# Distance tiles of a graph layer: from one 128-row matmul each to pairs on two 32-row groups

**Profiler page.** How to read it: one execution, slowest core, us unless ns; L and a number is a source line. 1 busy time by engine, 2 the same in 40 slices (tenths; PEclk the granted TensorE clock), 3 DMA queues, 4 the chain that set the end, 5 groups by cost and what they waited for, 6 DMA issues and landing times.

```text
span 2395.5 us, 41551 instructions
## 1 busy us (share of the span) xinstructions
PE 2304.4 (96%) x15188; PEld 1505.2 (63%) x15188; DVE 1422.3 (59%) x3077; ACT 874.8 (37%) x1538; POOL 537.1 (22%) x481
## 2 busy tenths in 40 slices
PE   6599999999999999999999999999999999999998
PEld 5475665747566485765747566574756647576673
DVE  6874664638467374745637465563846637474653
ACT  4342433324243332433334243332424333243431
POOL 1031221303122131311303122130312213131220
PEclk9799999999999999999999999999999999999998
DMA  5220211202121030211202021120211103021110
GB/s 194 88 61 27 67 58 45 71 11 88 36 63 62 11 98 18 85 40 46 71 18 93 23 73 53 44 72 18 85 33 63 62 11 98 18 85 40 38 51 27
DMA packets 68824, 134.53 MB, mean 56 GB/s; under 512 B 8438, under 2 KB 12150, under 8 KB 68598
## 3 DMA queue, kind: packets, MB, share of 16 engines
q1 hardware_dynamic: 65958, 128.96, 16.9%
q10 hardware_dynamic: 2640, 2.62, 0.3%
HBM read 114.32 MB, written 17.24 MB: 55 GB/s over the span
## 4 chain that ended last, share of the span: by engine, by line
issue 66%; POOL 18%; PE 11%; DVE 3%; ACT 1%; DMA 1%; POOLq 0%; SPq 0%; DVEq 0%; ACTq 0%
POOL a_lo L821 11%; PE ps L1413 4%; PE ps L1268 4%; POOL m_lo L817 3%; POOL a_hi L828 3%; PE ps L1361 2%; POOL rstd L811 1%; PE ps L508 0%; DVE w_lo L374 0%; PE ps L522 0%; PE ps L1346 0%; POOLq L820 0%; DMA w_raw<-in_weights 0%; DVE w_raw L388 0%; PE ps L557 0%
## 5 line engine op out<-in xcount | busy, mean ns | idle before, releaser
L1413 PE MATMUL ps<-seq_hi,w_hi 128*128 128x256 f16 (+1 forms) x2560 | 699.2, 273 | 0.2
L1413 PE MATMUL ps<-seq_hi,w_lo 128*128 128x256 f16 (+1 forms) x2560 | 698.3, 273 | 0.0
L1413 PE MATMUL ps<-seq_lo,w_hi 128*128 128x256 f16 (+1 forms) x2560 | 698.1, 273 | 0.0
L821 POOL TENSOR_TENSOR a_lo<-E,a_hi 128x512 f16<-128x512 f32 x256 | 310.4, 1215 | 697.6 <-ACT a_hi L886 697.4
L879 ACT ACTIVATE E<-ps,nsq 128x512 f32<-128x512 f32 x256 | 176.1, 688 | 484.3 <-PE ps L1346 348.6
L1094 DVE SCALAR_TENSOR_TENSOR E<-E,adj 128x512 f32<-128x512 f32 x256 | 203.6, 805 | 226.2 <-ACT E L879 226.0
L1413 PEld LDWEIGHTS ps<-seq_lo,w_hi 128*128 128x128 f16 x2560 | 250.2, 98 | 71.6
L828 POOL TENSOR_TENSOR a_hi<-h_hi,a_lo 128x512 f32<-128x512 f16 x64 | 85.7, 1339 | 930.9 <-ACT a_lo L947 930.9
L1413 PEld LDWEIGHTS ps<-seq_hi,w_hi 128*128 128x128 f16 x2560 | 249.4, 97 | 47.3 <-issue 2.1
L1413 PEld LDWEIGHTS ps<-seq_hi,w_lo 128*128 128x128 f16 x2560 | 249.1, 97 | 32.3
L1233 DVE SCALAR_TENSOR_TENSOR a_lo<-ps,a_lo 128x512 f32<-128x512 f32 x64 | 44.3, 692 | 372.5 <-PE ps L1268 369.2
(11 more groups left out here) (189 smaller groups left out, 3729.4 us busy)
## 6 DMA issues: line engine op xcount, KB each, us to landing
adj<-in_adj_t SPq DMA_DIRECT2D x256, 256.0 KB, 2.7
xrow<-in_x SPq DMA_DIRECT2D x16, 512.0 KB
tr<-in_x SPq DMA_DIRECT2D x32, 256.0 KB, 2.7
out<-c2f SPq DMA_DIRECT2D x32, 256.0 KB, 2.1
out<-tr SPq DMA_DIRECT2D x32, 256.0 KB, 2.4
xrow<-in_x SPq DMA_DIRECT2D x16, 484.0 KB
c2f<-in_x SPq DMA_DIRECT2D x32, 242.0 KB
w_raw<-in_weights SPq DMA_DIRECT2D x8, 512.0 KB, 4.8
```

Of the source, the lines that this page charges most:

```text
L821: nc.gpsimd.tensor_tensor(a_lo[:, j % T], E[:, j % 2], a_hi[:, j % T], ALU.subtract).then_inc(pool_alo, 1)
L1413: ins = nc.tensor.matmul(ps[:, bank, at:at + width], w[:, col:col + P], v[:, k, s, a:a + width], start=(k == 0 and a == 0 and i == 0), sto ...
```

**Timings so far.**

- time, median of 3 (us): 2395.57 (2393.6 to 2396.79)
- span of the profiled execution (us): 2395.5
- PE busy: 2304.4 us, 96%
- DVE busy: 1422.3 us, 59%
- ACT busy: 874.8 us, 37%
- POOL busy: 537.1 us, 22%
- granted TensorE clock, most of the span: 0.9 or more of full speed
- distance matmuls: 256
- transposes of the stacked rows: 256

**Task.**

```python
h = jnp.maximum(_layernorm(x, axis=-1), 0.0)
...
s = h @ w_se.T + b_se                                  # (16, 1024, 3)
sq = jnp.sum(s * s, axis=-1)
dist = sq[:, :, None] + sq[:, None, :] - 2.0 * jnp.einsum('bnd,bmd->bnm', s, s)
A = jnp.exp(-dist) * mask                              # mask is the adjacency, (16, 1024, 1024)
x_nmp = jnp.einsum('bnm,bmd->bnd', A, msg)
...                                                    # beside it: two convolutions, then a GRU over both
```

**Patch.** The 24 rows are written twice into the stacked buffers, at columns 0 and 32, so that after the transpose they stand on partitions 0 to 23 and 32 to 55. The VectorE copies carry twice the elements. A call of `distances` now issues two matmuls, for pieces j and j + 1, into the two PSUM banks: the first reads partitions 0 to 23, the second 32 to 55. It is called for even j only, at the place of the even piece. It waits for the exponentials of both preceding pieces.

```diff
+GROUP = 32
@@ VectorE, stacking of the parts
+                rs, ls = (buf[:].rearrange("p t (g c) -> p t g c", c=GROUP)[:, :, 0:2] for buf in (RS, LS))
                 for k, (left, right) in enumerate(PAIRS):
                     if first(b) and left == 0:
-                        nc.vector.memset(LS[:, :, 4 * k + 3:4 * k + 4], -1.0)
-                    nc.vector.tensor_copy(RS[:, :, 4 * k:4 * k + 4], parts[right][:])
-                    ins = nc.vector.tensor_scalar(LS[:, :, 4 * k:4 * k + 3], parts[left][:, :, 0:3], 2.0, None, ALU.mult)
+                        nc.vector.memset(ls[:, :, :, 4 * k + 3:4 * k + 4], -1.0)
+                    nc.vector.tensor_copy(rs[:, :, :, 4 * k:4 * k + 4], parts[right][:].unsqueeze(2).to_broadcast([P, T, 2, 4]))
+                    ins = nc.vector.tensor_scalar(ls[:, :, :, 4 * k:4 * k + 3],
+                                                  parts[left][:, :, 0:3].unsqueeze(2).to_broadcast([P, T, 2, 3]), 2.0, None, ALU.mult)
                 ins.then_inc(stack_done, 1)
@@ TensorE, distances(j)
                     if j >= 2:
-                        pe.wait_ge(act_exp, PIECES * b + j - 1)
-                    nc.tensor.matmul(ps[:, BANK_DIST[j % 2], :], LT[:, t * P:(t + 1) * P], RT[:, h * HALF:(h + 1) * HALF],
-                                     start=True, stop=True).then_inc(pe_dist, 1)
+                        pe.wait_ge(act_exp, PIECES * b + j)
+                    for i in range(2):
+                        rows = slice(GROUP * i, GROUP * i + 4 * len(PAIRS))
+                        nc.tensor.matmul(ps[:, BANK_DIST[i], :], LT[rows, (t + i) * P:(t + i + 1) * P],
+                                         RT[rows, h * HALF:(h + 1) * HALF], start=True, stop=True).then_inc(pe_dist, 1)
@@ TensorE, places between the convolution's steps
                 for t in range(T):
-                    between.setdefault((0, 22 + 7 * t), []).append(lambda t=t: distances(t))
                     between.setdefault((1, 3 + 9 * t), []).append(lambda t=t: passing(t))
-                    between.setdefault((1, 4 + 9 * t), []).append(lambda t=t: distances(T + t))
+                    if t % 2 == 0:
+                        between.setdefault((0, 22 + 7 * t), []).append(lambda t=t: distances(t))
+                        between.setdefault((1, 4 + 9 * t), []).append(lambda t=t: distances(T + t))
```

**Forecast.** TensorE was taken to bound the kernel where the change acts. Stall 0.85, VectorE 0.2 and five pairs' net switch cost made 1.25 us a batch, 20 us over 16, shaded to 17: 2413 us, range 2394 to 2432.

**After the run.** The kernel now needs 0.63% more time.

| | before | after |
|---|---|---|
| time, median (us) | 2395.44 (2393.6 to 2396.79) | 2411.76 (2411.43 to 2412.13) |
| span of the profiled execution (us) | 2395.5 | 2410.3 |
| PE busy (us) | 2304.4 | 2303.3 |

The changed kernel takes 1.0063 times as long (95% interval 1.005 to 1.0076), 16.3 us more.

A forecast was written before the change was run, and what follows sets the result against it.

The forecast's parts named there:

- TensorE is the bound: At the distance matmuls among gapless convolution matmuls: whatever a pair saves or costs on TensorE goes into the end time in full.
- The stall: First half of each batch: pairs wait for exponentials held by GpSimd; pair 6 and 7 comes 0.85 us late.
- VectorE's copies: VectorE's additions for writing the rows twice were called small and given 0.2 us a batch.
- The switch between 128 rows and the row groups: At each pair TensorE changes to 32-row groups and back; 0.25 us a pair, an estimate no row shows directly.
- The saving: The two distance matmuls of a pair run side by side: 0.21 us in place of 0.42, 27 us over 128 pairs.
- The sum: Per batch 0.85 + 0.2 + 5 x (0.25 - 0.21) = 1.25 us; over 16 batches 20 us, shaded to 17.
- The other side: Free switching and no stalled pair keep the whole 27 us, giving 2368 us; faster by over 0.2% had chance 0.12.

**Why the prediction was right, and which terms were off.**

The main cause of the 16.3 us is a stall of TensorE of 1.1 us a batch on average (0.9 to 1.5), in each of 16 batches. Distances issued in pairs wait for the exponentials of both pieces of the pair before, and in the first half of a batch the newer of the two is late. PE's idle time for ScalarE at the distance matmul went from nothing to 15.5 us. With the two pairs concerned issued four convolution steps later, and nothing else altered, the kernel took 2397.44 us where the kernel before took 2398.08 on the same chip: the loss was gone. With the pairs on all 128 rows, without any row group, it stayed (17.5 us above before). The prediction was 2413 us in a range of 2394 to 2432; 2411.76 was measured. Its mechanism held; three of its terms were off in size and partly made up for one another.

- **TensorE is the bound, so what a pair costs there goes into the end in full.** It held: 256 single matmuls that each cost 0.20 us more made the kernel 52 us slower.
- **The stall.** The step was that ScalarE's exponentials are held by GpSimd and not by TensorE, while the new wait ties TensorE to them. It held: the exponentials of pieces 3 and 5 wait for GpSimd before and after. GpSimd is the last link only: the lateness begins on VectorE, which multiplied the first two pieces 3.3 us after their exponentials had ended (857.55 against 854.22). The prediction put the pair of pieces 6 and 7 at 0.85 us late, and 0.2 us more for VectorE's larger copies, 1.05 us together. In the trace that pair starts at 868.72, where the old matmul of piece 6, moved by the 5.10 us by which the first distance matmul of the batch is later (852.46 against 847.36), would have stood at 867.61: 1.11 us. It is about that in ten of the batches, 0.92 us in four, and 1.48 us in the first and the last. By the runs on 128 rows about 0.1 us of it is the copies, so the stall alone, an estimate, is 1.0 us and not 0.85. The 0.85 was read from a batch in which the exponential of piece 5 starts 15.32 us after the first distance matmul; in the other ten batches before it is 15.48 us or more, and the pair starts 0.74 us after that exponential's start, not 0.67. Nearly all of it is taken at the pair before, pieces 4 and 5 (1.04 us), as that pair waits for the exponential of piece 3; the last pair of the half adds 0.10 us.
- **VectorE's copies.** They were given 0.2 us a batch and cost about 0.1. Two neighbouring copies start 0.086 us apart instead of 0.077, and the stacking as a whole takes 1.03 us instead of 0.93. With the pairs on all 128 rows, going from two-fold copies to single ones brought the third pair 0.10 us nearer to the matmul ahead of it (from 1.05 to 0.95 us) and shortened a batch by 0.1 us. The times of those two runs, 0.9 us apart, are within their spread; the traces carry this term.
- **The switch between 128 rows and the row groups.** It was put at 0.25 us a pair, between nothing and a tail waited out twice (0.34 us). It is 0.20 to 0.21 us, 0.09 on entry and 0.11 on exit. This is the term that was furthest off in what it does: the prediction had a pair cost 0.04 us more than it saves, and it costs as much as it saves, to 0.01 us. The Trainium skill ("TensorEngine Tiling (Array Packing)", Key Properties) says that changing the tiling mode drains the engine; the trace agrees with a cost at every change, and gives it its number.
- **The saving.** Side by side the second matmul is free, as assumed: both fill 0.39 us. The Trainium skill ("TensorE: Matmul & The Clock Gate", Part 3: Packing small matmuls) describes the same, small matmuls on distinct row groups that run concurrently; the trace agrees with it. But the 27 us were taken back by 128 switches of 0.20 to 0.21 us, 26 to 27 us. With the stall taken away the balance shows: 0.6 us under before, with an interval of the ratio of 0.9987 to 1.0007 that holds no change, and 0.03 to 0.04 us less a batch in the trace.
- **The sum.** 0.85 + 0.2 + 0.2 made 1.25 us a batch, 20 us, and it was shaded to 17 without a row to stand on. With the measured terms it is 1.0 + 0.1 + 0, about 1.1 us a batch, 17 to 18 us. The profiled executions lie 14.8 us apart and the medians 16.3; the two kernels also differ, by -1.5 to +1.4 us in single places, where the loop over the batches goes back to its start, and what sets that is open. That the shaded 17 lies so near the measured 16.3 is luck: the stall was put too low, the copies and the switch too high, and nothing said by how much to shade.
- **The other side.** The prediction's strongest way to a faster kernel, 2368 us, needed a free switch and no stall. The runs show that neither comes true by itself: the pairs stalled, and even with the stall taken away the switch leaves nothing of the gain that the times show.

**What to carry to other kernels.**

Before two waits are joined into one, ask which engine sets the pace of what is waited for: here a chain over ScalarE, VectorE and GpSimd started late, as VectorE had other work first, and then moved at 2.5 to 2.6 us a piece, no faster than TensorE issued them; tying TensorE to its newer link turned slack into 1 us of idle time a batch. Row groups pay by the number of matmuls between two switches: with 512 columns each, a lone matmul between full-array work loses 0.20 us and a pair just breaks even, so only more matmuls between two switches could gain, which was not tried. Before two batches of two kernels are compared, see that they are alike: here two batches of one kernel differ by 0.18 us, more than the 0.1 us of a term that was to be read from them. Read the price of a matmul from the starts of its neighbours; the busy time of the distance line halved while nothing was saved.

**What the runs showed of the hardware.**

The weight loads show the switch as well. Timeline of the weight loads (PEld) of the kernel after, around the second pair:

```profile
857.21 0.10 PEld L1419 LDWEIGHTS ps<-seq_hi,w_lo 128*128 128x128 f16 x1
857.51 0.09 PEld L1351 LDWEIGHTS ps<-RT,LT 24*128 24x128 bf16 x2 [0.21 <-issue]
857.84 0.10 PEld L1419 LDWEIGHTS ps<-seq_hi,w_hi 128*128 128x128 f16 x1 [0.23 <-issue]
857.85 0.10 PEld L1419 LDWEIGHTS ps<-seq_lo,w_hi 128*128 128x128 f16 x1
```

In the steady convolution a load starts about 0.11 us ahead of its matmul, under the one before. At both ends of the pair that lead is lost: the pair's loads start at 857.51 with matmuls recorded at 857.52, and the first load behind it at 857.84 with its matmul at 857.84. A load takes 0.09 to 0.10 us, about what is lost at each end. Whether the late loads are the price or only go with it is not separated by any run. Using 24 rows in place of 128 makes a single matmul no shorter (0.385 against 0.379 us recorded).

One more thing was there in both kernels. Inside the body of the loop over the batches the first stacked transpose comes 140.0 us after that of the batch ahead before, and 140.9 to 141.1 us after, but 143.6 to 145.2 us later before and 143.6 to 146.3 us after where the loop over the batches goes back to its start. The two kernels differ there by -1.5 to +1.4 us in single places with no sign that stays, so the effect of the change is better read from the batches in between.
